# Phases of a call in several lines of the list schedule, with offsets per kind of phase

## The diff under test

The instructions of a phase stay as they were; what decides their order is changed. The phases of a call are dealt to several lines per engine by their kind (`LINES`), so phases of one call may pass each other. Each order that used to follow from the single line, such as the reuse of a buffer, is now a need of its own in the tables, and some needs between calls are stated for other phases than before. The assumed durations are replaced, each block's end gets a fixed delay before others may use it (`AFTER`), and a change between matmuls on narrow column groups and others is charged on TensorE (`LOAD`). Start times are compared in ticks of 0.075 us, and ties go by a new key: an offset per stage, engine and kind (`PULL`), one per call (`CALL_PULL`), and the length of the chain behind the block. The programs, which were generators per call, become functions per phase. A few waits are added: `normalised` waits for the attention call before, and the maxima of B count steps in a semaphore of their own.

```diff
 def output_phases(p, kind, i, on_needs, far):
     if kind == "on":
-        p.put(("on", i), ("PE", 0.5, *on_needs[0]), ("DVE", 1.4, *on_needs[1]))
+        if i >= 2:
+            on_needs[0].append(("oNT", i - 2, "PE"))
+        p.put(("on", i), ("PE", 0.44, *on_needs[0]), ("DVE", 1.3 if far else 0.63, *on_needs[1]))
...
-        p.put(("prod", q), ("DVE", 0.08 * len(runs(q)) + 0.534 * len(of), *needs), ("PE", 0.95 if r < 3 else 1.15 if g == NG - 1 else 1.0))
+        p.put(("prod", q), ("DVE", 0.067 * len(runs(q)) + 0.534 * len(of), *needs), ("PE", 0.86 if r < 3 else 1.12 if g == NG - 1 else 0.98))
...
+AFTER = {"PE": 0.2, "DVE": 0.13, "ACT": 0.16, "POOL": 0.1, "SP": 0.0, "DMA": 0.0}
+LOAD, CLOCK = 0.1, 0.95
+TICK, DEPTH = 0.075, 1.78
+
+PULL = {
+    ("A", "ACT"): {"p": 680},
+    ("A", "DVE"): {"prod": 4460},
+    ("A", "PE"): {"turn": 690, "qk": 930, "tS": 1660, "on": 670, "oNT": 270, "pr": 210},
+    ("B", "DVE"): {"S": 200},
+    ("B", "PE"): {"S": 944, "mT": 620, "ST": 938},
+    ("F", "ACT"): {"tanh": -200},
+    ("F", "DVE"): {"stats_2": 1110, "close": -990},
+    ("F", "PE"): {"turn": -270, "lg": -350, "hid": -5, "gT": -210},
+}
...
     if first == ("xn", "DVE"):
         needs.append((prev, ("turn", 1), "PE"))
         if prev.stage == "B":
-            needs.extend([(prev, ("out", 2), "DMA"), (prev, ("mx", 1), "DVE")])
-        else:
-            needs.append((prev, ("tS", 0), "DVE"))
-    if first == (("turn", 0), "PE") and prev.stage == "B":
-        needs.append((prev, ("ST", 6, 0), "ACT"))
+            needs.append((prev, ("out", 2), "DMA"))
...
+    if first == (("turn", 0), "PE"):
+        needs.append((prev, ("v", 1), "PE"))
     if first == (("qk", 0), "PE"):
         needs.append((prev, ("pr", TT - 1), "DVE") if prev.stage == u.stage else
-                     (prev, ("tS", TT - 1), "DVE") if u.stage == "B" else (prev, ("PV", 12), "PE"))
+                     (prev, ("tS", TT - 1), "DVE") if u.stage == "B" else (prev, ("out", 2), "DMA"))
     if u.stage == "A" and first == (("prod", 0), "DVE"):
         needs.append((prev, ("on", TT - 1), "PE"))
...
+LINES = {
+    "A": {"prod": 1, "sT": 1, "tS": 2, "p": 2, "write": 2, "read": 3, "pA": 4, "pB": 4, "oT": 4, "far": 5, "far_den": 6,
+          "on": 7, "oNT": 8, "pr": 9},
+    "B": {"S": 1, "mx": 1, "mT": 2, "ST": 3, "PV": 4, "oT": 4, "on": 5, "oNT": 6, "pr": 7},
+    "F": {"hid": 1, "gexp": 2, "gates": 2, "gT": 3, "gb": 3, "eo": 4, "ln_b": 5},
+    "setup": {},
+}
...
+    def urgency(x):
+        u, name, engine = x
+        kind = name[0] if isinstance(name, tuple) else name
+        return PULL.get((u.stage, engine), {}).get(kind, 0) + CALL_PULL[u.stage][u.nth] - DEPTH * rank[x]
...
-                if e != "DMA":
+                if e == "PE":
+                    t = max(t + LOAD, free[e] + (LOAD if tiled(x[0], x[1]) != last_tiled else 0.0))
+                elif e != "DMA":
                     t = max(t, free[e])
-                key = (t, -rank[x])
+                key = (int(t / TICK + 0.5), first[x])
...
-            free[e] = t + blocks[x]
-        done[x] = t + blocks[x]
+            free[e] = t + blocks[x] / (CLOCK if e == "PE" else 1.0)
+        done[x] = t + blocks[x] / (CLOCK if e == "PE" else 1.0) + AFTER[e]
```

More of the change, by code:

```diff
@@ L352, in between_calls @@
         return needs
+    for same in [x for x in at[:n] if x.stage == u.stage][-1:]:
+        if u.stage == "A":
+            if first == (("qk", 0), "PE"):
+                needs.append((same, ("prod", len(SETS) - 1), "PE"))
+            if first == (("v", 0), "PE"):
+                needs.append((same, ("oNT", TT - 1), "PE"))
+        elif first == (("v", 0), "PE"):
+            needs.append((same, ("PV", len(STEPS) - 1), "PE"))
     if first == ("stats", "DVE"):
@@ L406, in fills_of, with line_of, tiled @@
     return [phase], "DVE"
+LINES = {
[4 more added lines that the diff above has]
+    "setup": {},
+}
+def line_of(u, phase):
+    kind = phase[0] if isinstance(phase, tuple) else phase
+    return u, LINES[u.stage].get(kind, 0)
+def tiled(u, phase):
+    kind = phase[0] if isinstance(phase, tuple) else phase
+    return kind in ("prod", "PV", "eo") or u.stage == "A" and kind == "oT"
 def ordered():
@@ L446, in ordered @@
             ranked(x)
+    def urgency(x):
+        u, name, engine = x
+        kind = name[0] if isinstance(name, tuple) else name
+        return PULL.get((u.stage, engine), {}).get(kind, 0) + CALL_PULL[u.stage][u.nth] - DEPTH * rank[x]
+    first = {x: urgency(x) for x in blocks}
     done, free, order, fills = {}, {e: 0.0 for e in queues}, {e: [] for e in queues}, {}
@@ L477, in ordered @@
         for e, of in queues.items():
-            for u, line in of.items():
-                if heads[e][u] == len(line):
+            for which, line in of.items():
+                if heads[e][which] == len(line):
                     continue
-                x = line[heads[e][u]]
+                x = line[heads[e][which]]
                 t = start_of(x)
@@ L509 @@
 ORDER, FILLS = ordered()
[L512 to L516, removed]
 def play(engine, **programs):
-    running, ahead = {}, {}
     for u, name in ORDER[engine]:
[L523 to L528, removed]
+        programs[u.stage](u, name)
 ATTN_SETUP = 11
@@ new lines, in causal_attention @@
+            def causal_attention(u, name):
+                kind, n = name
+                if kind == "out":
+                    sp.wait_ge(*SETTLED)
+                    sp.wait_ge(*nth(u, ("hi_ready", "mid_ready", "lo_ready")[n], 4))
+                    for side in range(2):
+                        for slot_, parts in enumerate(STACK):
+                            if parts[side] == n:
+                                sp.dma_start(stack_dram[side, slot_].rearrange("p (m t) -> p m t", m=KD),
+                                             split[n][:, side * KD:(side + 1) * KD, :]
+                                             ).then_inc(sem["B"]["split_written"], 16)
+                elif kind == "stack":
+                    if n == 0:
@@ new lines, in causal_attention @@
+                    for side, st in enumerate([q_st, k_st]):
+                        rows_ = stack_dram[side].rearrange("s p c -> (s p c)").rearrange(
+                            "(r h t) -> r h t", r=len(STACK) * HD, h=H)
+                        sp.dma_start(st[0:len(STACK) * HD, 4 * n:4 * n + 4, :], rows_[:, 4 * n:4 * n + 4, :]
+                                     ).then_inc(sem["B"]["stack_read_" + str(n)], 16)
+                else:
+                    sp.wait_ge(*SETTLED)
+                    sp.wait_ge(*bank_read(u, ("mT", n)))
+                    sp.dma_start(maxima_dram[n].rearrange("s h t -> (s h) t"), max_T[0:3 * HPT, n, :]
+                                 ).then_inc(sem["B"]["maxima_written" + PARITY[n]], 16)
+                    sp.wait_ge(*SETTLED)
+                    sp.wait_ge(*nth(u, "maxima_written" + PARITY[n], 16))
+                    sp.dma_start(q_st[6 * HD:6 * HD + 3, n * HPT:(n + 1) * HPT, :], maxima_dram[n]
+                                 ).then_inc(sem["B"]["maxima_read" + PARITY[n]], 16)
@@ L1115, in setup @@
+            def setup(u, name):
                 act.wait_ge(setup_dve, DVE_SETUP)
@@ L1160, in counted @@
             def counted(u):
-                for which in ("norm_step", "dve_step"):
+                for which in ("norm_step", "max_step", "dve_step") if u.stage == "B" else ("norm_step", "dve_step"):
                     assert step[u, which] == SIGNALS[u.stage][which], (u, which, step[u, which])
@@ new lines, in local_attention @@
+                kind, i = name[0:2] if isinstance(name, tuple) else (name, 0)
+                if kind == "stats":
+                    dve.wait_ge(x_loaded[u.batch % HOMES], 16 * (u.batch // HOMES + 1))
+                    moments(u, x_, norms["AB"], EPS)
+                elif kind == "xn":
+                    normalised(u, x_, norms["AB"])
+                elif kind == "prod":
+                    hf, g, _, r = PRODUCTS[SETS[i][0]]
+                    if i == 0 and attention_before(u):
+                        dve.wait_ge(*bank_full(attention_before(u), ("on", TT - 1)))
+                    if g == 0 and r == 0:
+                        for x in latest(u, [("qk", hf), ("qk", KD + hf)]):
+                            dve.wait_ge(*bank_read(u, x))
+                    if i >= RQ:
+                        dve.wait_ge(*products_used(u, i - RQ))
+                    for run in runs(i):
+                        col, at, c = PRODUCTS[run[0]][2], PAD - SLOTS[slot(run[0])], len(run)
+                        k = kT[:, hf, at:at + T]
+                        k = bass.AP(k.tensor, k.offset, [k.ap[0], [4, c], [1, T]])
+                        ins = nc.vector.tensor_tensor(prod[i % RQ][:, col:col + c, :],
+                                                      qT[:, hf, :].unsqueeze(1).broadcast_to([P, c, T]), k, ALU.mult)
+                    ins.then_inc(sem["A"]["prod_made"], 1)
```

(117 more changed lines are left out.)

1101 lines of the change are left out of this document (466 added, 635 removed), and 3 rows, old and new, of the table CALL_PULL.

## What the kernel has to compute

```python
x = x + local_attention(layernorm(x))     # 44 offsets: 0..40, 96, 128, 384; 16 heads of 16
x = x + experts(layernorm(x))             # sigmoid encoder, 8 experts, top 2, decoder, layernorm
x = x + causal_attention(layernorm(x))    # 16 heads of 16, softmax over the past
x = x + experts(layernorm(x))
```

## Where the time went without the edit

| | before |
|---|---|
| median of three runs | 1934.95 us (1934.87 to 1941.15) |
| the profiled execution's own time | 1931.68 us |
| its span | 1929.6 us |
| TensorE matmul busy | 1686.2 us, 87% of the span |
| VectorE busy | 1294.0 us, 67% |
| ScalarE busy | 803.3 us, 42% |
| mean granted TensorE clock | 0.951 of full speed |
| share of DMA engines' time, main queue | 20.7% |

### Its profile

The page is one execution under the profiler, slowest core; times in us unless marked ns, Lnnn a source line. Parts: engine busy times, 40 slices in busy tenths (PEclk is TensorE's granted clock), DMA queues, the critical chain, the costliest instruction groups (busy, mean ns, idle before and its releaser), DMA issues. The chain is left out here.

```text
span 1929.6 us, 28636 instructions
## 1 busy us (share of the span) xinstructions
PE 1686.2 (87%) x10769; PEld 886.9 (46%) x10800; DVE 1294.0 (67%) x3138; ACT 803.3 (42%) x1473; POOL 125.1 (6%) x155
## 2 busy tenths in 40 slices
PE   4589879889999899999899899998899798997976
PEld 1153544345543654446353554436444255453443
DVE  6958763885769756786759757696666855746433
ACT  1123326244454345344453445444454153543623
POOL 1010110011000100001000110002000111000000
PEclk9899878999999999999999999999999899998988
DMA  8210250015000430014200250005200024104000
GB/s 299 81 72 13 108 168 3 13 74 180 24 24 13 166 110 25 13 55 155 68 24 13 108 168 3 23 13 208 69 24 1 13 107 152 29 2 132 3 12 12
DMA packets 50143, 133.99 MB, mean 69 GB/s; under 512 B 6184, under 2 KB 22504, under 8 KB 45352
## 3 DMA queue, kind: packets, MB, share of 16 engines
q1 hardware_dynamic: 50008, 132.16, 20.7%
HBM read 80.99 MB, written 46.04 MB: 66 GB/s over the span
## 5 line engine op out<-in xcount | busy, mean ns | idle before, releaser
L1237 DVE TENSOR_TENSOR arena_AB<-qT,kT 128x2048 f32<-128x2048 f32 (+3 forms) x240 | 397.7, 1717 | 30.0 <-PE bank L1543 17.3
L1459 PE MATMUL bank<-arena_F,kept 128*128 128x512 f32 (+1 forms) x544 | 263.9, 610 | 18.1 <-ACT arena_F L972 4.9
L1295 DVE CUSTOM_DVE_ANT_0 bank<-bank,causal_b 128x512 f32<-128x512 f32 (+3 forms) x512 | 234.6, 523 | 45.7 <-PE bank L1617 44.5
L1543 PE MATMUL bank<-arena_AB,slot_w 128*32 128x512 f32 x1408 | 203.6, 620 | 49.1 <-DVE arena_AB L1237 48.5
L1088 ACT ACTIVATE arena_F<-bank,kept 128x512 f32<-128x512 f32 x256 | 168.9, 691 | 136.7 <-PE bank L1459 134.0
L1053 ACT ACTIVATE arena_AB<-bank 128x512 f32<-128x512 f32 (+1 forms) x352 | 177.3, 574 | 77.8 <-PE bank L1633 76.7
L1459 PEld LDWEIGHTS bank<-arena_F,kept 128*128 128x128 f32 (+1 forms) x544 | 92.5, 188 | 119.5 <-issue 91.7
L1617 PE MATMUL bank<-arena_AB 96*128 96x512 bf16 (+3 forms) x512 | 126.8, 338 | 18.9 <-DMA arena_AB<-stacks 10.8
L1631 PE MATMUL bank<-arena_AB 99*128 99x256 bf16 (+3 forms) x512 | 130.3, 311 | 8.0 <-DMA arena_AB<-maxima 7.7
L1459 PE MATMUL bank<-cont_hi,we 128*128 128x512 f32 x256 | 127.7, 499 | 3.6 <-DVE arena_AB L1295 2.6
L1728 PE MATMUL bank<-arena_F,kept 128*64 128x512 f32 x512 | 126.0, 613 | 4.4 <-ACT arena_F L1088 3.4
(11 more groups left out here) (191 smaller groups left out, 2457.4 us busy)
## 6 DMA issues: line engine op xcount, KB each, us to landing
arena_AB<-band SPq DMA_DIRECT2D x32, 1344.0 KB, 6.0
arena_AB<-stacks SPq DMA_DIRECT2D x64, 384.0 KB, 8.7
stacks<-arena_AB SPq DMA_DIRECT2D x48, 256.0 KB, 2.9
band<-arena_AB SPq DMA_DIRECT2D x32, 328.0 KB, 2.2
stacks<-xnT SPq DMA_DIRECT2D x32, 256.0 KB, 2.8
band<-kT SPq DMA_DIRECT2D x4, 1352.0 KB, 20.3
stacks<-xn SPq DMA_DIRECT2D x16, 256.0 KB, 3.7
kept<-kept_pack SPq DMA_DIRECT2D x1, 3797.0 KB, 18.9
```

The lines of the kernel that those rows point to most:

```text
L1237: ins = nc.vector.tensor_tensor(prod[i % RQ][:, col:col + c, :], qT[:, hf, :].unsqueeze(1).broadcast_to([P, c, T]), k, ALU.mult)
L1295: ins = nc.vector.tensor_tensor_reduce(out=s, in0=s, in1=causal[:, (TT - 1 - i) * P:T], scale=-1.0, scalar=BIG, op0=ALU.add, op1=ALU.min, ...
L1459: ins = nc.tensor.matmul(out(ps), w, x, start=n == 0, stop=n == len(pairs) - 1)
L1543: ins = nc.tensor.matmul(ps[HS * col:HS * (col + 1), :], slot_w[:, slot(n), :], prod[i % RQ][:, col, :], start=r == 0, stop=False, skip_gr ...
```

## On the chip

The edit saved 5.5% of the run time.

The changed kernel takes 1830.1 us (median of four runs, 1828.6 to 1834.8) against 1938.1 us for the kernel before (four runs, 1934.9 to 1942.9), a ratio of 0.9445 with a 95% interval of 0.9415 to 0.9475. The profiled execution spans 1826.6 us, 103.0 us less than that of the kernel before.

A forecast was written before the change was run, and what follows sets the result against it. The prediction took TensorE to bound the kernel, busy for 1686.2 of 1930 us. From 1935 us it took 34 us of waits and 20 us at the ends, giving 1881 us, between 1842 and 1926 us.

The forecast's parts named there:

- The matmul time as a floor: TensorE, whole kernel: no arithmetic goes away, so matmul time (1686.2 us busy) stays and only the 243.8 us idle can move.
- the charge that the prediction named and set to nothing: TensorE's ordering: counting a change between narrow and full matmul groups was worth nothing that the prediction could price.
- Half of two waits, 34 us: TensorE's waits for VectorE's products (48.5 us) and the normalised outputs (20.0 us): half of 68.5 us go, 34 us.
- The offsets pull products forward: VectorE: the offsets bring products earlier, using its slack of 171.3 busy of 240 us in the middle; no separate size.
- A quarter of the ends, 20 us: 0 to 240 and 1680 to 1930 us: of 83 us idle without loading, a quarter comes back, 20 us.
- The way to the other side, 1981 us: In-order queues: early phases block those behind, product and output waits grow two thirds, 46 us added; chance of slower 0.11.

## Looking back

### Why the prediction was right on the direction and wrong on the size

The main cause of the measured outcome: free lines (phases of one call may pass each other) and offsets (which phase goes first among those that can start) together give TensorE another order. In it TensorE goes from matmuls of one kind to another 1195 times in place of 1750, is at its lower clock for less of its busy time, and has twelve expert calls behind it in place of eleven when the eighth call of attention A makes its products. Neither lines nor offsets do it alone. With the offsets at zero the kernel took 2020.9 us, with single lines and the offsets kept 1999.0 us, with both undone 1985.6 us, and with both 1830.1 us. Against the kernel before, the 103.0 us of the spans are 39.6 us of TensorE work at full clock, 30.7 us of time lost to the lower clock (half of the busy time at a granted clock of 0.5, an estimate) and 32.7 us of idle time.

That expert work stands beside the products of attention A and the raw scores of attention B, where VectorE sets the pace, tells why the parts alone lose. For the gain over the kernel before it counts at one place above all, the raw scores of B's first call, where that kernel had no expert work: around them 13.0 us were idle and 10.2 us lost to the lower clock, in the changed kernel 1.1 us and nothing. In the calls that follow it had expert work at both places too.

**The matmul time as a floor.** The prediction said that no arithmetic goes away, so only the 243.8 us of idle time can move. This is the step that failed. TensorE's busy time fell by 70.3 us, twice as much as its idle time. Part of busy time is not arithmetic, and three things in it moved.

- The clock. The kernel before has 146 us of busy time at half clock, the changed one 85 us. The rows that the prediction read gave a granted clock of 0.84 to 0.99 in every stretch but the first.
- Changes of kind. 555 fewer go with 39.6 us less work, 71 ns each. When the changed kernel's two sides, the experts and the attentions, were made to alternate, 569 changes more came with 47.0 us, 83 ns each; with single lines 383 more with 32.0 us, 84 ns. These are averages. 196 of the 555 lie between narrow column groups and full matmuls, the charge that the prediction named and set to nothing: at 93 ns in front of a narrow group (522 against 429 ns from start to start) they are worth about 18 us, an estimate. 125 lie at the experts' hidden tiles. For the other changes between full matmuls the starts show no cost.
- The end of a group before a wait. Eight matmuls of products between two waits are 1.06 us of busy time, in an unbroken run of 32 they are 0.91 us. This is why changes of kind do not tell the whole: with the offsets at zero the work rose by 19.2 us with only 25 changes more, and with the offset of A's products alone taken away it rose by 19.0 us with 93 changes fewer. In the first TensorE waits 148 times for products, in the second 165 times, in the changed kernel 41 times, and the products' share of the rise is 14.3 and 16.9 us.

A straight fit over the eleven kernels here puts the three counts together, as an estimate: 0.14 us for a change between narrow and full, 0.09 us for one at a hidden tile, none for other changes and 0.23 us for each idle time of TensorE give the work of every kernel to within 4.5 us, above a constant. By it, the changes between narrow and full are worth 28 us, those at hidden tiles 11 us and the fewer idle times 3 us, against the 39.6 us measured. The starts alone show less beside a raw score, 0.03 us for two changes at a hidden tile (median of five rounds), so the shares are rough.

```profile
1120.32 1.06 PE L1566 MATMUL bank<-arena_AB,slot_w 128*32 128x512 f32 x8 [1.14 <-DVE arena_AB L1268]
```

```profile
599.46 3.64 PE L1580 MATMUL bank<-arena_AB,slot_w 128*32 128x512 f32 x32
```

The first line is TensorE's timeline with the offsets at zero, the second that of the changed kernel.

**Half of two waits, 34 us.** The prediction took back half of TensorE's waits for VectorE's products and for A's normalised outputs. The wait for the normalised outputs nearly went, 20.0 to 1.1 us, and the wait for products grew, 48.5 to 57.2 us: 10 us together in place of 34. In the steady middle (480 to 1440 us) idle time hardly changed, 75.6 to 72.6 us.

**The offsets pull products forward.** The prediction took the offset of 4460 on A's products to bring them earlier on VectorE. The sign was misread. The smaller key goes first and the offset is added to it, so 4460 puts the products behind all other blocks of VectorE that could start in the same tick. That is what lets the experts' short VectorE blocks through: with this one offset taken away, products ran for 49.1 us without a break and TensorE's wait for them was 135.4 us. But with this offset alone and all others at zero the kernel took 2029.7 us, no better than with none: it fills only the products' place, and B's raw scores then stand alone.

**A quarter of the ends, 20 us.** The number came near by luck: the idle time of 60 to 240 us and from 1680 us on fell from 82.7 to 67.4 us, by 15.3 us. But in 60 to 240 us it rose, from 35.1 to 37.7 us, and from 1680 us on it fell because this end is shorter, 146.6 in place of 249.6 us; its idle share is 20% against 19%. Not forecast were 13.7 us in 240 to 480 us, which the prediction counted to the middle.

**The way to the other side, 1981 us.** An order fixed from assumed durations can lose; it was given as the rival and did not happen to the whole change. Its parts did lose: new durations, delays and needs without lines and offsets took 1985.6 us, 2.4% more than the kernel before. Which of these does that was not tried.

**What is settled and what is open.** With lines kept, the offsets work as a set: none 2020.9 us; A's products on VectorE with the phases of A and B on TensorE 1978.3 us; with the experts' added 1905.2 us; all 1830.1 us. Not every offset helps by itself: without those of A on TensorE the 1978.3 us were 1963.3 us. The last step adds only the offset of A's exponentials on ScalarE, that of B's raw scores on VectorE and one for a single call; of its 77.8 us of span 61.4 us are lower clock. Which of the three it is was not tried. Nor do the experiments part long runs of one kind from good placing of the expert work in the idle and clock terms, because making the two sides alternate undid both.

### What to carry to other kernels

A busy engine is not a floor: split its busy time into work at full clock, time at the lower clock, the cost of changing between narrow and full groups and the ends of groups before waits, before summing what an order can give. When a static order is tuned by priorities, check by the code which way the key sorts, and test freedom and priorities together, since each alone can lose (here 2020.9 us with free lines alone and 1999.0 us with offsets alone) where both win (1830.1 us).

### What the runs showed of the hardware

A change of kind on TensorE goes with 0.07 to 0.08 us of work on average, by three pairs of kernels, but the sorts differ. In front of a group on 32 columns that follows a full matmul without a wait, the start came 93 ns (median of about 100 cases in the kernel before) later than after a matmul of the same kind. The Trainium skill, page TensorEngine Tiling (Array Packing), section Key Properties, says that changing the tiling mode drains TensorE; the 93 ns fit that, though no record shows the drain itself. Between full matmuls of other kinds the start came 0 ns later (median of 330 cases). At the experts' hidden tiles the starts beside a raw score are 0.31 to 0.32 us apart in place of 0.23, and a whole round of two hidden matmuls and a raw score of 256 columns loses 0.03 us (median of five).

The clock fell where TensorE looked busy. In the kernel with all offsets but three small ones (1905.2 us) TensorE was busy for 22.6 of 25 us at a mean granted clock of 0.66. It went to 1.2 GHz at 747.8 us; before that the engine had run eight matmuls of 8 columns and raw scores in groups of four, with one idle time of 0.37 us in front of a raw score, and in the 17.1 us that followed idle times of up to 1.08 us. In the changed kernel the fall at 798.5 us came behind idle times of 1.0 and 2.9 us in front of products. The Trainium skill, page TensorE: Matmul & The Clock Gate, section A second HAM failure mode: psum-queue depth-cycling, says that short idle times between groups of matmuls can make the clock go back and forth between half and full rate; the fall at the products agrees with it, while at the raw scores those 0.37 us are nearly all the idle time that the records show from 720 us to it. Over the kernels here that loss ran from 42.4 to 149.2 us.
